# Graph attention: one wait a block before the gathers into a ring of three buffers, in place of two

## The diff under test

GpSimd waits once before the fourteen gathers of a block, for the whole addition (the carried part included) of the block that held the buffer. The semaphore `half_done`, on which TensorE told of the first half, is gone.

```diff
-        half_done, agg_done, sums_got = sem("half_done"), sem("agg_done"), sem("sums_got")
+        agg_done, sums_got = sem("agg_done"), sem("sums_got")
...
             for i in range(BLOCKS):
                 u = i % RING
+                wait(pool, agg_done, i - 2)
+                pool.nop(nofuse=True)
                 for half in range(2):
-                    wait(pool, agg_done if half else half_done, i - 2)
-                    pool.nop(nofuse=True)
                     for t in HALVES[half]:
                         pool.indirect_dma_start(
...
                 if half == 0:
-                    last.then_inc(half_done, 1)
                     return
```

## The program it belongs to

```python
def _L0_gnn_ref(h, Wq, bq, Wk, bk, Wv, bv, Wo, bo, rows, cols):
    q = (h @ Wq + bq).reshape(n, HD, HEADS) * scaling
    k = (h @ Wk + bk).reshape(n, HD, HEADS)
    v = (h @ Wv + bv).reshape(n, HD, HEADS)
    s = jnp.einsum('edh,edh->eh', q[rows], k[cols])
    m = jax.ops.segment_max(s, rows, num_segments=n)
    e = jnp.exp(s - m[rows])
    z = jax.ops.segment_sum(e, rows, num_segments=n)
    attn = e / z[rows]
    out = jax.ops.segment_sum(attn[:, None, :] * v[cols], rows, num_segments=n)
    return out.reshape(n, -1) @ Wo + bo
```

## Baseline

| | before |
|---|---|
| time, median of 3 | 6,027.9 us (6,025.02 to 6,029.23) |
| profiled execution, its own time | 6,029.13 us |
| its span | 6,027.6 us |
| busy over the span: TensorE, VectorE, ScalarE, GpSimd | 72%, 55%, 37%, 56% |
| gathers of the attention stage (L652) | 1,666, 950 ns each, 1,582.3 us busy |
| from 500 to 2,300 us: granted TensorE clock; DMA engines busy | 0.85 to 0.87; 0.83 to 0.84 |

### Profiler output for the unedited kernel

The page is one execution under the profiler, slowest core; times in us unless marked ns, Lnnn a source line. Parts: engine busy times, 40 slices in busy tenths (PEclk is TensorE's granted clock), DMA queues, the critical chain, the costliest instruction groups (busy, mean ns, idle before and its releaser), DMA issues. The chain is left out here.

```text
span 6027.6 us, 61751 instructions
## 1 busy us (share of the span) xinstructions
PE 4320.8 (72%) x18753; PEld 3425.9 (57%) x18753; DVE 3292.5 (55%) x6779; ACT 2208.2 (37%) x4609; POOL 3389.6 (56%) x3736
## 2 busy tenths in 40 slices
PE   3756888788888878779999999944545555554555
PEld 2545666666666666658888888733434444443444
DVE  4777889989898988844444444422222222222222
ACT  2435656656565565545555555500000000000000
POOL 1327777777777777600000000077777777777776
PEclk9987888888888888889999999967777777777777
DMA  7557888888888888734444444444444444444443
GB/s 123 201 146 243 261 255 262 260 257 261 257 261 257 261 259 258 239 140 191 191 192 191 192 191 191 186 117 121 118 121 120 120 120 119 120 119 120 119 121 107
DMA packets 449787, 1112.98 MB, mean 185 GB/s; under 512 B 137450, under 2 KB 214674, under 8 KB 424368
## 3 DMA queue, kind: packets, MB, share of 16 engines
q0 software_dynamic: 238816, 733.40, 40.6%
q1 hardware_dynamic: 149848, 372.23, 16.6%
q10 hardware_dynamic: 60792, 3.40, 1.2%
HBM read 806.43 MB, written 302.24 MB: 184 GB/s over the span
## 5 line engine op out<-in xcount | busy, mean ns | idle before, releaser
L1267 POOL DMA_INDIRECT msg_in<-msg_rows,msg_idx x1666 | 1585.6, 952 | 556.4 <-issue 507.2
L652 POOL DMA_INDIRECT kvg<-kv_rows,src_idx x1666 | 1582.3, 950 | 535.7 <-issue 495.0
L1329 PE MATMUL sum_ps_c<-msg_in,hot 128*128 128x256 f32 x3332 | 1016.4, 477 | 1042.3 <-DMA msg_in<-msg_rows,msg_idx 1042.3
L1329 PEld LDWEIGHTS sum_ps_c<-msg_in,hot 128*128 128x128 f32 x3332 | 812.3, 248 | 1246.5 <-issue 1086.6
L835 PE MATMUL sum_ps<-kvg,onehot 128*128 128x264 f32 x3332 | 985.0, 465 | 171.5 <-DVE kvg L729 171.5
L835 PEld LDWEIGHTS sum_ps<-kvg,onehot 128*128 128x128 f32 x3332 | 773.5, 236 | 362.2 <-issue 196.7
L1285 DVE SCALAR_TENSOR_TENSOR result<-sums_c,x_in 128x256 f32<-128x256 f32 x119 | 50.6, 425 | 1593.6 <-ACT sums_c L1317 1593.6
L1317 ACT COPY sums_c<-sum_ps_c 128x256 f32<-128x256 f32 x119 | 44.3, 372 | 2066.2 <-PE sum_ps_c L1335 2029.6
L824 PE MATMUL qe_ps<-q_win,onehotT 128*128 128x256 f32 x3332 | 516.1, 303 | 272.2 <-DVE kvg L675 236.3
L959 POOL DMA_DIRECT2D agg<-agg_rows x98 | 52.7, 538 | 1170.1 <-DVE x L1012 1170.1
L1169 PE MATMUL big_ps<-w_hi,h_hi 128*128 128x512 f32 x1568 | 661.9, 422 | 0.0
(11 more groups left out here) (186 smaller groups left out, 5213.5 us busy)
## 6 DMA issues: line engine op xcount, KB each, us to landing
msg_rows<-msg SPq DMA_DIRECT2D x196, 1024.0 KB, 4.1
local_wide<-local_rows SPq DMA_DIRECT2D x119, 448.0 KB, 5.6
q_win<-q_rows SPq DMA_DIRECT2D x119, 256.0 KB, 5.4
kvg<-kv_rows,src_idx POOLq DMA_INDIRECT x1666, 4.1
msg_in<-msg_rows,msg_idx POOLq DMA_INDIRECT x1666, 2.8
kv_rows<-kv POOLq DMA_DIRECT2D x98, 256.0 KB, 2.4
q_rows<-q POOLq DMA_DIRECT2D x98, 256.0 KB, 2.7
agg_rows<-sums SPq DMA_DIRECT2D x119, 132.0 KB, 3.9
```

The costliest lines, as they stand in the source:

```text
L652: pool.indirect_dma_start(out=kv[u][:, t, 0:2 * D], out_offset=None, in_=kv_rows, in_offset=bass.IndirectOffsetOnAxis(ap=src_idx[:, i, t:t ...
L1267: pool.indirect_dma_start(out=msg[u][:, t, :], out_offset=None, in_=msg_rows, in_offset=bass.IndirectOffsetOnAxis(ap=msg_idx[:, i, t:t + 1 ...
L1329: last = nc.tensor.matmul(sum_ps[u][:, :], hot[u][:, t, :], msg[u][:, t, :], start=t == 0, stop=t == B - 1 and isinstance(i, int) and i == 0)
```

## Timing with the edit

The edit hardly moved the run time (+0.19%).

The kernel after takes 6,038.5 us (median of 27 runs; 26 of them lie between 6,035.0 and 6,042.7, and one took twice the time with a granted clock of 0.291) against 6,027.7 us before (27 runs, 6,023.7 to 6,030.1). The ratio is 1.0019, 95% interval 1.0013 to 1.0025: slower by 0.19%, 10.7 us. The forecast was 44 us.

A forecast was written before the change was run, and what follows sets the result against it. The prediction took GpSimd's gathers to bound the attention stage, about 2,080 of 6,028 us. A loss of 0.38 us in each of 116 blocks, 44 us, gave 6,072 us, range 6,036 to 6,125, with later stages untouched.

The forecast's parts named there:

- GpSimd's issue sets the stage: Attention stage, about 2,080 of 6,028 us: set by GpSimd's gathers, fourteen a block, 1.25 us apart, 17.5 us.
- The change removes one wait, which cost nothing beyond the usual 0.3 us: GpSimd's waits before gathers: no work added, one wait a block removed, no gap before a gather longer than 0.3 us.
- GpSimd would stand 3.2 us longer there: Block shown: gathers into the freed buffer start at 1510.46, whole addition ends at 1513.71, so GpSimd stands 3.2 us longer.
- Between nothing and 0.95 us a block I take 0.38, over 116 blocks 44 us: Attention stage: loss chosen between no slowdown and the longest landing's 18.45 us a block; 0.38 us each, 44 us.
- The loop behind it: Attention stage, two blocks tied: issue 17.5, landing 3.8, product to addition 13.0, together 34.3 against 35.0 us; 0.7 us slack.
- A lower granted clock makes the addition later, and that no longer averages out: TensorE's addition in attention blocks: lower granted clock delays it, and the reduced lead no longer absorbs this; no separate size.

## Afterwards

### Why the prediction had the direction and not the size

**The main cause.** GpSimd's gathers set the pace of the attention stage, and after the change GpSimd stands idle for 12.1 us more ahead of the first two gathers of some blocks; the kernel takes 10.7 us more. With one wait for the whole addition GpSimd is told 3.31 us later that a buffer is free. In the kernel before, the signal of the first half came 3.3 to 5.4 us ahead of the first gather of a block, and GpSimd's sequencer, which takes the instructions and hands the gathers on to the engine, used that time to have gathers in hand. The whole addition ended only 0.04 to 2.1 us ahead of that gather, median 0.71. From the signal to the start of the first gather it takes 0.74 us, and 3.2 us to the start of the second in every sixth block; where the signal comes later than that, GpSimd idles. The runs that moved the signal bear this out. With the half's signal sent 1.8 us later, after twelve tiles in place of eight, the kernel took 6,029.3 us, 1.4 us above the kernel before. With two waits kept, but both for the whole addition, it took 6,039.5 us, as the kernel after. With the signal 0.41 us after the whole addition it took 6,071.0 us.

**GpSimd's issue sets the stage: right.** Before, its 1,666 gathers ran 1.25 us apart with no gap over 0.3 us, and from first to last gather the stage grew by 11.2 us, by GpSimd's gaps alone.

**"The change removes one wait, which cost nothing beyond the usual 0.3 us": right.** With both waits kept and both for the whole addition the kernel took 6,039.5 us, as with one.

**"GpSimd would stand 3.2 us longer there": wrong, and it is the first step that failed. By the trace it is 0.24 us.** The prediction took the gather at 1510.46 us for the first of its block, because the profile lets its idle time end with TensorE's signal. Counted from the first gather of the stage it is the twelfth of block 59; block 60 begins at 1514.21 us, and the whole addition ends at 1513.71. What ended at 1510.4 us was the wait of the *sequencer*, with gathers of the block before still in hand. The records of the two waits of block 60, and the gathers around them, in the kernel before:

```profile
L650 POOLq EVENT_SEMAPHORE  x1: 17/17/17, 1510.4 to 1510.4; - x1
...
L650 POOLq EVENT_SEMAPHORE  x1: 17/17/17, 1514.1 to 1514.1; - x1
```

```profile
1510.46 0.95 POOL L652 DMA_INDIRECT kvg<-kv_rows,src_idx  x1 [0.30 <-PE sum_ps L835]
...
1511.71 0.95 POOL L652 DMA_INDIRECT kvg<-kv_rows,src_idx  x1 [0.30 <-issue]
1512.96 0.95 POOL L652 DMA_INDIRECT kvg<-kv_rows,src_idx  x1 [0.30 <-issue]
...
1514.21 0.95 POOL L652 DMA_INDIRECT kvg<-kv_rows,src_idx  x1 [0.30 <-issue]
```

The second wait, which stands behind the eight gathers of the first half, passes at 1514.1 us, before the first of these eight has begun: the sequencer is eight gathers ahead. The Trainium skill, page "Advanced Engine Details and Errata", section "Engine Queue Depths", gives a depth of 8 for GpSimd on this chip. The trace comes near it: when this second wait passed, 6 to 9 gathers had been handed on and not begun, nine of them in 12 of 116 blocks; in these 12 too the sequencer came from the first wait to the second in the usual 3.68 us, so no full queue shows. At the place shown, the whole addition ended 0.50 us ahead of the first gather of block 60, so the later signal would cost 0.24 us there, the rest of the 0.74.

**"Between nothing and 0.95 us a block I take 0.38, over 116 blocks 44 us": this is the term that was mis-sized. Measured are 12.1 us of idle time, 0.10 us a block.** The loop behind it (gathers, landing, product to addition, then the gathers two blocks on: 34.3 us against 35.0, and 36.9 us at most) had three errors. The last gather of a block starts 16.3 us after the first and the landing counts from a gather's start, so the rows had landed 20.0 us after the first gather's start in the median, not 21.3. The long landings of up to 6.7 us, which made the upper bound of 0.95 us, belong to the early gathers of a block (5.8 us in the median for the third); the last gather landed after 3.7 us in the median and 5.5 at most. And the 0.74 us from signal to gather were left out. With the measured medians of the kernel before the loop is 20.0 + 12.8 + 0.74 = 33.5 us, 1.5 us below the 35.0. 0.38 us was the middle of a range that its upper bound had made too wide.

**"A lower granted clock makes the addition later, and that no longer averages out": the first half holds, the second is mostly wrong.** The additions that came ahead of gaps of 0.42 and 0.64 us took 9.37 us at a granted clock of 0.70 and 8.61 us at 0.76, against 7.87 us at 0.83 for a usual one. But the faster additions in between win lead back. In the kernel after, the signal came 0.76, 0.99, 1.31 and 2.07 us ahead of the first gathers of blocks 41 to 44. Then two slow additions, together 1.8 us over the pace of the gathers, brought it to the least that is possible, 0.74 us, in blocks 45 and 46. Of these 1.8 us only 0.45 us became idle time; the lead took the rest. That the additions are slow more often is not a cause by itself: whole additions more than 18.3 us apart are 17 before, 20 after, 29 with the signal later still and 17 with the half's signal after twelve tiles, and only the moment of the signal differs between these kernels. In the kernels before and after each of them follows on a block in which VectorE could multiply k only just as the last rows landed, so they come when the arithmetic has caught up with the gathers.

**Not foreseen at all: the sequencer's pause.** In blocks 8, 14, 20 and so on up to 116 it takes 2.07 us longer behind the first gather, in the kernel before too, where gathers in hand hide it. With the signal 0.64 us earlier than the whole addition the kernel took 6,037.4 us and so gave nothing back: first gathers hardly waited any more, but second gathers of every sixth block waited 6.9 us. What makes the pause stays open: six more gathers ahead of the stage left it in the same blocks, so a count of gathers is not what sets it off. How the 12.1 us of the kernel after would divide without the pause wasn't settled.

### What to carry to other kernels

The wait of an engine with a queue ends for its sequencer, not for its engine: count the instructions to find which one a signal lets go, and compare the signal with the time at which the engine runs out of instructions in hand. A release that arrives a little ahead of its use looks free on average; a queue needs it earlier than that, by the hand-over (0.74 us here) and by the sequencer's own pauses (2.07 us), so a partial release such as "first eight of fourteen tiles" can be worth its semaphore even where the wait for it costs nothing. It need not be as early as possible: the same release after twelve tiles did as well within the measurement. And where a loop is tight only now and then, count how much of a late step the steps between win back before multiplying a loss by all blocks.

### What the runs showed of the hardware

- From a passed wait to the start of the first indirect gather on GpSimd it is 0.71 us at least, to the second 1.96 us; the wait itself passes 0.02 us after the signal.
- GpSimd's sequencer hands indirect gathers on faster than the engine carries them out: eight gathers and the wait behind them passed in 3.68 us, where the engine takes 1.25 us for each. Up to nine stood in hand. A wait in the stream holds back all gathers behind it: in the kernel before, eight gathers can't be handed on until the half's signal has come, and 2 to 4 older ones are left by then.
- The sequencer makes a pause of 2.07 us in every sixth block, at the same blocks (8, 14, 20 and so on up to 116) in all nine kernels, whatever the number of waits and with six more gathers too; its source isn't known.
- The first gathers of a block land later than the last: in the kernel before 5.8 us after their start for the third, 3.7 us for the last, in the median.
- In these kernels GpSimd's idle time ahead of two gathers of a block gives the time of the kernel within 3 us, from 1 to 43 us.
